# Layer norm ahead of the modulation columns, an earlier routing chain for the seventh batch, and a 256-word clear behind the late indirect DMAs

### Which function is being tuned?

```python
mod = (silu(c) @ wmod).reshape(8, 6, 1, 128)          # c: 8 x 128
sa, ca, ga, sb, cb, gb = (mod[:, i] for i in range(6))
ga, gb = (sign(g) * max(abs(g), 0.25) for g in (ga, gb))
h = layernorm(x) * (1 + ca) + sa
x = x + ga * causal_attention(h)                      # 16 heads of 8 channels
h = layernorm(x) * (1 + cb) + sb
x = x + gb * moe(h)                                   # 8 experts, top 2, FF 512, gelu
```

### Which lines change?

It has three parts. At the start the norm of the first batch stands ahead of the copies of the columns on DVE, the columns lie in another bank (`COLS`), PE no longer waits for the columns ahead of the transposes, and one idle product stands where seven stood. In the tables the seventh batch's chain stands earlier and parts of the first expert tiles are moved; the first half's sums of the eighth batch (`o0_T`, `on0`) stand `HELD` = 6 steps later. `spare` has 256 words.

```diff
+HELD = 6
...
+def due_held(n, g):
+
+    b = due(n - HELD, g)
+    return b if b == B - 1 else None if due(n, g) == B - 1 else due(n, g)
...
-SOON = {"norm2": 11, "h2a": 19, "h2b": 18, "row_b": 19, "h2_T": 18, "h2": 17, "logit": 15, "gexp": 16,
+SOON = {"norm2": 17, "h2a": 24, "h2b": 21, "row_b": 26, "h2_T": 20, "h2": 19, "logit": 19, "gexp": 22,
...
-ROUTE_SOON = 14
-SCATTER6_AT = [ROUTE + g for g in (2, 3, 6, 10, 13, 13, 14, 15)]
+ROUTE_SOON = 21
+SCATTER6_AT = [ROUTE + g for g in (-20, -14, -13, -9, -6, -4, -4, -3)]
...
-DOWN_AT = [57, 64, 67, 72, 85]
+DOWN_AT = [54, 64, 67, 70, 86]
...
-        - (SOON.get(name, 0) if b == B - 2 else 0) + (LAST_GB if name == "gb" and b == B - 1 else 0)
+        - (SOON.get(name, 0) if b == B - 2 else 0) + (LAST_GB if name == "gb" and b == B - 1 else 0) \
+        + (HELD if name == "o0_T" and b == B - 1 else 0)
...
-        spare = sb("spare", [P, 3 * P])
+        spare = sb("spare", [P, 2 * P])
...
+        COLS = TB + 1
...
-                last = mm(ps[:, M, j * B:(j + 1) * B], wmod_sb[:, z * C:(z + 1) * C], csilu[:, :],
+                last = mm(ps[:, COLS, j * B:(j + 1) * B], wmod_sb[:, z * C:(z + 1) * C], csilu[:, :],
                           start=True, stop=True)
             last.then_inc(S["modT_mm"], 1)
-            idle_products(7, SB_)
-            pe.wait_ge(S["mod_T"], 4)
+            idle_products(1, SB_)
...
+            def copy_columns():
+
                 dve.wait_ge(S["modT_mm"], 1)
-                cp(saT[:, :], ps[:, M, 0:B]).then_inc(S["mod_T"], 1)
+                cp(saT[:, :], ps[:, COLS, 0:B]).then_inc(S["mod_T"], 1)
...
                 if n == 2:
                     modulation_columns()
+                if n == AT["norm1"] + 1:
+                    copy_columns()
...
-                    b = due(n, AT["on0"][k])
+                    b = due_held(n, AT["on0"][k])
```

More of the change, by code:

```diff
@@ L105, with due, unit @@
 LAST = ROUTE + 56
+def due(n, g):
+    b, s = divmod(n - g, UB)
+    return b if s == 0 and 0 <= b < B else None
+def due_held(n, g):
+    b = due(n - HELD, g)
+    return b if b == B - 1 else None if due(n, g) == B - 1 else due(n, g)
+def unit(n, g):
+    b, s = divmod(n - g, UB)
+    return (b, s) if 0 <= b < B else (None, None)
 def cuts(n):
@@ L115, in parts_until @@
     return sum(cuts(i) for i in range(n)) + j * cuts(n) // NT + 1
[L118 to L127, removed]
 PV_AT = [SHIFT + g for g in (8, 12, 13, 23, 23, 25, 27, 34, 34, 44, 45, 46)]
@@ L146 @@
 SCATTER_AT = [ROUTE + g for g in (17, 21, 34, 34, 37, 47, 48, 52)]
-SOON = {"norm2": 11, "h2a": 19, "h2b": 18, "row_b": 19, "h2_T": 18, "h2": 17, "logit": 15, "gexp": 16,
-    "rank": 21, "ids": 9, "oT": 1, "proj": 12, "x1": 11, "stat2": 11, "mean2": 9, "dev2": 12, "o_T": 1}
-ROUTE_SOON = 14
-SCATTER6_AT = [ROUTE + g for g in (2, 3, 6, 10, 13, 13, 14, 15)]
-SCATTER5_AT = [ROUTE + g for g in (14, 15, 15, 16, 18, 20, 22, 26)]
-FIRST_TILES = 6
-SLOT_T_AT = [41, 45, 57, 58, 67, 72, 73]
-UP_AT = [44, 56, 58, 70, 70, 74]
-DOWN_AT = [57, 64, 67, 72, 85]
[L156 to L162, removed]
+SOON = {"norm2": 17, "h2a": 24, "h2b": 21, "row_b": 26, "h2_T": 20, "h2": 19, "logit": 19, "gexp": 22,
+    "rank": 25, "ids": 14, "oT": 2, "proj": 13, "x1": 11, "stat2": 11, "mean2": 11, "dev2": 13, "o_T": 1}
+ROUTE_SOON = 21
+SCATTER6_AT = [ROUTE + g for g in (-20, -14, -13, -9, -6, -4, -4, -3)]
+SCATTER5_AT = [ROUTE + g for g in (14, 15, 15, 16, 16, 16, 23, 23)]
+FIRST_TILES = 6
+SLOT_T_AT = [41, 45, 55, 58, 67, 70, 82]
+UP_AT = [44, 55, 58, 65, 70, 73]
+DOWN_AT = [54, 64, 67, 70, 86]
+TABLE_AT = 41
+GELU_AT = [42, 52, 57, 79, 81, 85]
+COPY_AT = [41, 52, 60, 64, 68, 69, 76]
+FINISH_AT = [67, 67, 68, 80, 81]
+SEND_AT = [96, 96, 96, 98]
+SLOT_IN_AT = 9
+LAST_GB = -14
 WARM_AT = [(3, 2), (8, 4), (13, 3), (25, 20), (40, 3)]
@@ L1085, in modulation_columns @@
                 tt(csilu[:, :], csig[:, :], cT_sb[:, :], ALU.mult).then_inc(S["c_set"], 1)
+            def copy_columns():
                 dve.wait_ge(S["modT_mm"], 1)
-                cp(saT[:, :], ps[:, M, 0:B]).then_inc(S["mod_T"], 1)
-                ts(caT[:, :], ps[:, M, B:2 * B], 1.0, None, ALU.add).then_inc(S["mod_T"], 1)
-                cp(sbT[:, :], ps[:, M, 2 * B:3 * B]).then_inc(S["mod_T"], 1)
-                ts(cbT[:, :], ps[:, M, 3 * B:4 * B], 1.0, None, ALU.add).then_inc(S["mod_T"], 1)
+                cp(saT[:, :], ps[:, COLS, 0:B]).then_inc(S["mod_T"], 1)
+                ts(caT[:, :], ps[:, COLS, B:2 * B], 1.0, None, ALU.add).then_inc(S["mod_T"], 1)
+                cp(sbT[:, :], ps[:, COLS, 2 * B:3 * B]).then_inc(S["mod_T"], 1)
+                ts(cbT[:, :], ps[:, COLS, 3 * B:4 * B], 1.0, None, ALU.add).then_inc(S["mod_T"], 1)
                 nc.vector.memset(carry[:, :], 0.0).then_inc(S["mod_T"], 1)
```

### What does the profiler show before the change?

One profiled execution on the slowest core, in us unless ns is written; L12 is line 12 of the kernel. 1 busy time (PEld: TensorE's weight loads), 2 busy tenths in 40 slices (PEclk: granted clock), 3 DMA queues, 4 the chain that ended last, 5 costly groups with the idle time before them and its releaser, 6 DMA issues.

```text
span 526.6 us, 11210 instructions
## 1 busy us (share of the span) xinstructions
PE 485.0 (92%) x3578; PEld 269.6 (51%) x3594; DVE 377.4 (72%) x1309; ACT 281.4 (53%) x527; POOL 330.0 (63%) x618
## 2 busy tenths in 40 slices
PE   8789999999999999999999999989989999999940
PEld 4224445355454454554554554544458677777730
DVE  3579988789989999999999999843254234333554
ACT  1400477567677776776777676866272444334210
POOL 5240354445757867867868777875818888775560
PEclk9979999999999999999999999989999999999985
DMA  3588868647666465565464360142193466444069
GB/s 92 162 220 228 267 217 234 186 151 228 174 139 196 128 198 174 151 185 177 104 155 135 74 167 10 57 132 84 31 336 85 137 196 178 149 145 137 6 201 318
DMA packets 70930, 83.51 MB, mean 159 GB/s; under 512 B 8330, under 2 KB 59303, under 8 KB 68438
## 3 DMA queue, kind: packets, MB, share of 16 engines
q1 hardware_dynamic: 51894, 59.60, 40.4%
q10 hardware_dynamic: 13856, 15.15, 8.9%
q0 software_dynamic: 5120, 8.04, 4.7%
HBM read 44.79 MB, written 35.80 MB: 153 GB/s over the span
## 4 chain that ended last, share of the span: by engine, by line
PE 56%; DVE 23%; issue 8%; DMA 5%; POOL 4%; ACT 1%; POOLq 0%; SPq 0%; DVEq 0%; ACTq 0%
PE ps L765 10%; PE ps L791 10%; DVE ps L1177 10%; PE ps L638 8%; PE ps L690 8%; PE ps L663 7%; PE ps L563 2%; DVE negmax L1177 2%; DVE ln L1143 2%; POOL slots_dram L1652 2%; DVE negmax L1181 2%; PE ps L601 1%; PE ps L644 1%; PE ps L775 1%; DMA krows<-k_dram 1%
## 5 line engine op out<-in xcount | busy, mean ns | idle before, releaser
L945 ACT ACTIVATE prob<-ps 128x512 f32<-128x512 f32 (+1 forms) x352 | 181.5, 559 | 80.3 <-PE ps L663 68.0
L1177 DVE CUSTOM_DVE_ANT_0 ps<-ps,maskrow 128x512 f32<-128x512 f32 (+1 forms) x256 | 155.5, 635 | 14.5 <-PE ps L638 13.4
L1606 POOL TENSOR_SCALAR_AFFINE_SELECT prob<-prob 128x128 f32<-128x128 f32 (+2 forms) x308 | 103.3, 347 | 74.0 <-ACT prob L945 68.4
L638 PE MATMUL ps<-krows,qrows 72*128 72x128 bf16 (+3 forms) x512 | 130.6, 306 | 8.3 <-DMA krows<-k_dram 3.7
L663 PE MATMUL ps<-qrows,krows 75*128 75x128 bf16 (+3 forms) x512 | 126.9, 301 | 2.5 <-DMA qrows<-mT 1.3
L638 PEld LDWEIGHTS ps<-krows,qrows 72*128 72x128 bf16 x512 | 45.4, 99 | 84.4 <-DVE negmax L1177 48.0
L690 PE MATMUL ps<-prob,vpad 128*32 128x128 f32 (+3 forms) x1024 | 85.7, 442 | 0.0
L999 ACT ACTIVATE qrows<-ps,b_sb 128x512 f32<-128x512 f32 x64 | 43.5, 687 | 71.8 <-PE ps L765 70.1
L1652 POOL DMA_INDIRECT slots_dram<-rows,index x64 | 65.3, 1020 | 22.1 <-issue 15.8
L1665 POOL DMA_INDIRECT picks_dram<-qrows,dest x64 | 62.4, 974 | 24.9 <-DVE qrows L1406 13.0
L1181 DVE TENSOR_REDUCE negmax<-ps 128x2 f32<-128x512 f32 (+1 forms) x96 | 61.2, 681 | 4.9 <-PE ps L644 4.9
(11 more groups left out here) (145 smaller groups left out, 545.0 us busy)
## 6 DMA issues: line engine op xcount, KB each, us to landing
qrows<-q_dram SPq DMA_DIRECT2D x48, 192.0 KB
krows<-k_dram SPq DMA_DIRECT2D x48, 192.0 KB
slots_dram<-empty ACTq DMA_DIRECT2D x32, 258.0 KB, 4.0
krows<-slots_dram SPq DMA_DIRECT2D x16, 516.0 KB, 5.2
vpad<-in_w SPq DMA_DIRECT2D x30, 256.0 KB, 3.2
k_dram<-kpart SPq DMA_DIRECT2D x40, 128.0 KB, 1.9
rows<-modB SPq DMA_DIRECT2D x8, 512.0 KB
picks_dram<-zeros ACTq DMA_DIRECT2D x8, 512.0 KB
```

Of the source, the lines that this page charges most:

```text
L638: last = mm(bank[:, i * w:(i + 1) * w], qrows[0:SROWS, b % 2, h, qb * P:(qb + 1) * P], krows[0:SROWS, b % 2, h, 0:w], start=(i == 0), stop ...
L945: fn(prob[:, s % PRING, 0:w], ps[:, TB + ring(s, TRING), 0:w], ACT.Exp, scale=SCALE)\
L1177: nc.vector.tensor_tensor_reduce(ps[:, SB_ + ring(s, SRING), 0:w], ps[:, SB_ + ring(s, SRING), 0:w], maskrow[:, T - w:T], -1.0, -NEG, ALU. ...
L1606: sel_(out=blk, in_=blk, compare_op=ALU.is_ge, fill=0.0, base=0, pattern=[[0, nh], [1, P]], channel_multiplier=-1).then_inc(S["masked"], 1)
```

### How fast was the old version?

| | |
|---|---|
| median of three runs | 525.59 us |
| time of the profiled execution | 528.29 us |
| its span, first to last instruction | 526.6 us |
| PE, POOL, DVE, ACT busy | 92%, 63%, 72%, 53% of the span |
| granted TensorE clock, mean | 0.974 |
| attention without scores of the eighth batch (345 to 372 us) | PE busy 24.99 of 27 us |
| experts (385 to 498 us) | PE busy 112.23 of 113 us |

### What happened to the run time?

The kernel now needs 1.0% less time.

The changed kernel takes **522.52 us** (median of 21 runs, 519.82 to 530.38), the kernel before 529.03 us in the runs beside it (21 runs, 523.25 to 533.77). The ratio leaves out runs in a slower state, into which either kernel now and then falls, and is therefore not the quotient of these two medians: 0.9898, with a 95% interval from 0.9873 to 0.9922. That is a gain of 5.4 us, between 4.1 and 6.7. Forecast were 521.0 us, 517.6 to 524.6, and a gain of 4.6, counted from the 525.59 us of the first three runs; the 21 runs put the kernel before 3.4 us higher. By the bound of 2% that is no change.

The account below looks back on a forecast made before the run. PE, full in the experts, was taken as the bound, so an earlier begin comes through. Terms 1.6 + 2.4 + 1.0 + 0.4 = 5.4 us, less half of 1.7, gave 4.6: 525.6 - 4.6 = 521.0 us, range 517.6 to 524.6.

Parts of the forecast that it names:

- Start, 1.6 us: First batch's start: six idle products fewer, clock still rising near 11.2 us, first k product at 13.6 us; gain 1.6 us.
- Rival 1: Start: the clock rises later, as idle products go and transposes replace them; gain 0.4 in place of 1.6 us; chance 0.20.
- From the first k to 345 us, nothing: Between the first k product and 345 us: same order in both programs, so the start's shift is kept.
- The seventh batch's chain, 2.4 us: Seventh batch on PE: 1.39 us wait and 1.7 us of half clock go, 0.7 us copy wait comes; gain 2.4 us.
- the 1.7 us: Seventh batch: cost of 3.4 us at half clock, counted as gain; half taken off because it need not recur.
- Hand-over, 1.0 us: Attention to experts: PE's 0.96 us wait for the first slots goes, with 1.5 us to spare; gain 1.0 us.
- rival 2: Hand-over: the seventh batch's slots still land behind PE; gain about 0.5 in place of 3.4 us; chance 0.13.
- The pause: Shorter clear between scatters: 0.13 us less each, 0.9 us over seven periods, worth nothing by itself once slots have spare time.
- Rival 3: Experts: shorter clear lengthens the indirect DMAs and POOL becomes the bound; 8.2 us slower, 533.8 us; chance 0.05.
- HELD, nothing: Eighth batch's first-half transposes and normalisation moved where DVE and the bank are free; cost nothing, 1.3 us without that cover.
- Experts, 0.4: First expert tiles: `down` of the first tile ahead removes 0.73 us idle, a gelu wait comes; gain 0.4 us.

Follow-up runs that it names:

- E5: The changed kernel again, unedited, for a second profiled execution; ratio to the kernel before 0.9904.
- E1: The kernel before with the start part of the change alone (norm ahead of columns, one idle product for seven); ratio to the kernel before 0.9964.
- E4: The changed kernel with a clear of 384 words again in place of 256; ratio to the kernel before 0.9907.
- E11: The changed kernel with the first expert tile's `down` late again, as before the change; ratio to the kernel before 0.9943.
- E12: The kernel before with the seventh batch's inverse deviation behind one scatter of the sixth batch, not three; ratio to the kernel before 1.0000.
- E2: The kernel before with the new tables and held sums alone, old start and clear of 384 words; ratio to the kernel before 0.9924.
- E6: The changed kernel with the seventh batch's inverse deviation behind three scatters of the sixth batch again; ratio to the kernel before 0.9960.
- E8: The changed kernel with the seventh batch's projection one unit later, as before the change; ratio to the kernel before 0.9969.
- E10: The changed kernel with HELD = 0, the eighth batch's first sums back in their old place; ratio to the kernel before 0.9947.
- E3: The kernel before with a clear of 256 words in place of 384, nothing else; ratio to the kernel before 0.9965.
- E7: The changed kernel with a clear of 128 words in place of 256; ratio to the kernel before 0.9921.

### Why was the prediction right, and where it was not?

The forecast was 521.0 us and a gain of 4.6; measured are 522.52, within the range, and a gain of 5.4, which the interval sets between 4.1 and 6.7. Its bound (PE is full in the experts, so an earlier begin comes through) held: 7.75 us at the first tile, 8.1 at the last `down`.

*Start, 1.6 us.* Right in its own case: k at 13.70 us in E5 against the forecast 13.6, after transposes that began at 8.40, as forecast, and took 1.06 us at half clock (0.85 forecast). But that case is rare, 2 of 14 executions; in the others full clock comes early and the part is worth 0.9. Rival 1 did not come: in E5 the clock rose within q's products (1.32 us for what takes 1.10 at full clock), that is between 10.96 and 12.1 us, as it rose near 11.2 before. The Trainium skill's rule (TensorE: Matmul & The Clock Gate, Part 4: PE-mode transpose) that the full rate does not engage for transposes is not borne out: four take 0.63 us at full and 1.06 at half clock.

*From the first k to 345 us, nothing.* The prediction took it that the shift of the first k is kept up to there. The profiles don't show that. From the first k to the seventh batch's head transposes the fourteen executions took between 326.99 and 333.06 us, a spread larger than the whole gain. Four of them (E1, E4, E5, E11) took 331.33 us or more, and in these the granted clock fell between 95 and 100 us (0.63, 0.71, 0.81 and 0.73 in the mean); in the other ten it was 1.00 there, and they took 328.96 us or less. Busy times of that stretch in E1 and in the changed kernel (PEclk is the last but two):

```profile
95.00:100.00 5.00, 5.00 (x40) 1.65 (x32) 1.97 (x10) 2.32 (x5) 1.83 (x5) 0.63 0.32 82
95.00:100.00 5.00, 5.00 (x33) 1.91 (x30) 4.94 (x19) 4.11 (x10) 3.52 (x11) 1.00 0.58 168
```

Each of the four was the longest run of its kernel. E1 began k 2.95 us earlier than the kernel before and came to the head transposes later (344.41 and 343.90 us). So the gain of the start rests on E1's times (0.4 to 3.3 us). All four have the new start; with four executions of the old one it is open whether the start has a part in that fall.

*The seventh batch's chain, 2.4 us.* This term was too large, and wrong in one part. Right: POOL's lateness goes (1.08 us by E12), the 0.78 us for the copy come. Projection to transposes falls from 6.92 to 5.82 us and the projection stands 0.38 us nearer to the head transposes: 8.70 becomes 7.22, which is 1.5 us. But 0.9 of that are the two units that stood ahead of the transposes and now stand behind them (347.56 to 348.44 us above). Of PE's waits 1.39 us went and 0.78 came, which leaves 0.6. Wrong: "without that gap I also expect the clock to stay at 2.4 GHz". The same wait of 1.39 us was in E1, with no fall. Busy times by stretch in E1 behind its wait, and in E2 and E4 behind the 0.78 us of the new tables (PEclk is the last but two):

```profile
351.00:355.00 4.00, 2.61 (x27) 1.39 (x29) 2.50 (x6) 2.71 (x6) 3.63 (x4) 1.00 0.03 11
```

```profile
342.00:346.00 4.00, 3.22 (x18) 2.27 (x20) 1.31 (x7) 1.34 (x3) 1.49 (x2) 0.67 0.50 158
```

```profile
346.00:350.00 4.00, 3.23 (x18) 1.90 (x18) 1.50 (x6) 1.47 (x3) 1.49 (x2) 0.63 0.48 144
```

Half clock was there in 1 of 4 executions of the old order and 4 of 10 of the new; where it comes it costs 1.4 us to the transposes (8.6 against 7.2). No run shows that the change removes it, and taking half of it off the sum was too little: all of the 1.7 us had to go.

*Hand-over, 1.0 us.* The wait is gone, with 1.5 us to spare forecast and none found; landing was taken as 2.37 us (2.23 and the issue) and is 3.51, and 3.03 to 4.32 in the other five executions of these tables with 256 words. That made rival 2 half true in E6, E8, E10 and E11, where PE waited 0.33 to 1.14 us. The term itself was too small. With the old order and full clock PE waited not 0.96 us for the slots but 1.36, and 0.45 us for the seventh batch's choice besides, which was not counted. Both waits are gone in the changed kernel. PE in E1:

```profile
362.50 0.18 PE L751 MATMUL ps<-sel,upper 128*128 128x8 bf16 x1 [0.45 <-DVE sel L1295]
...
383.23 0.66 PE L775 MATMUL ps<-ident,krows 128*128 128x128 f32 x4 [1.36 <-DMA krows<-slots_dram]
```

*Chain and hand-over together*, without half clock: 38.82 us (E1) become 36.28 and 36.33, a gain of 2.5 us, and 2.4 of it is time in which PE no longer stands. The stretch from the head transposes to the first tile's transposes in E1, then in the changed kernel (length, busy us of PE first):

```profile
344.41:383.23 38.82, 34.38 (x299) 17.25 (x299) 13.97 (x67) 20.54 (x41) 26.53 (x38) 1.00 0.31 94
339.84:376.12 36.28, 34.20 (x299) 17.35 (x299) 13.91 (x67) 19.32 (x40) 24.34 (x38) 1.00 0.32 99
```

Forecast were 2.4 + 1.0 - 0.8 = 2.6 us: 1.6 for the chain, where PE's waits give 0.6, and 1.0 for the hand-over, where they give 1.8. That the sum held is luck: one term was too large by what the other was too small.

*The pause.* "Worth nothing by itself" came out so in the times (E4 0.9907, the change 0.9898), for another reason than spare time: landing took it. In the old order it is worth 1.0 us up to the first tile (E3). Rival 3 fell with E7.

*HELD, nothing.* No row shows a cost, but without it the index would be 1.4 us later (E10). The direction was overlooked: it takes DVE's wait for PE out of the choice.

*Experts, 0.4.* 0.73 to 0.34 us in the profiles, 0.44 by E11.

By rows, then, 0.9 to 1.5 + 2.5 + 0.4 = 3.8 to 4.4 us. The 1.0 to 1.6 us up to the measured 5.4 are not located; the interval of the gain begins at 4.1. The 6.9 us between the two profiled executions are more, for before's had its clock rise late and fall at the seventh batch, and the change's had neither.

### What carries over to other kernels?

Price a step by the chain that ends last through it (here 5.8 us from projection to transposes): an instruction moved beside that chain only moves the wait. Profile the same kernel twice before an effect of the clock is put down to an edit. Where a hand-over hangs on the last of a row of small DMAs, look at the packets between its issue and its landing, and leave spare for what may stand in front of them (0.5 to 2 us here).

### What did the runs show of the hardware?

A load of instructions is one packet of some 0.95 us on one DMA engine, and data packets came out behind it: an indirect DMA of 48 packets landed 2.37 us after its issue without meeting one, and 2.86 to 4.32 us in the eight executions that met one. The indirect DMA's own 0.97 us on POOL did not change with clears of 440, 335 and 226 ns ahead of it; a single one took 1.48 us. And a wait of PE for 1.4 us was followed by half clock in one execution (before) and left the granted clock at 1.00 in two (E1, E8), while 0.78 us was followed by half clock in four of eight.
